# Expert weights loaded by GpSimd's queue instead of ScalarE's

### What is the reference?

```python
h = filtered_and_rotated(x) @ W_in + b_in          # 4096 tokens x 256
probs = softmax(h @ W_gate + b_gate)               # 8 experts
topv, topi = top_k(probs, 2)
route = topv / sum(topv)                           # two experts per token
mid = relu(h @ W1[e] + b1[e])                      # 256 -> 1024, float32
eout = mid @ W2[e] + b2[e]                         # 1024 -> 256
out = x + (sum over e of route * eout) @ W_out + b_out
```

### What was edited?

The loads of W1, W2 and the last bias of ranks 1 to 7 are issued by GpSimd. Rank 1's stand behind the gathers of the third and fourth tile; those of rank j+2 stand in GpSimd's order behind the scatter of the tile before, W1 in phase 1 and W2 with the bias in phase 2. Two new semaphores count them; rank 0's loads stay with SyncE.

```diff
@@ -234,6 +234,7 @@
         s_brow, s_b3f = sem("bias_rows_loaded"), sem("bias_copies_loaded")
         s_x = [sem(f"x_loaded{i}") for i in range(NG)]
         s_w1, s_w2 = sem("w1_loaded"), sem("w2_loaded")
+        s_w1p, s_w2p = sem("later_w1_loaded"), sem("later_w2_loaded")
 
         s_id = sem("identity_ready")
         s_mask = sem("mask_ready")
@@ -553,6 +554,18 @@
                     :, bass.ds(e, 1), :].rearrange("p e c -> p (e c)"),
                     cbits[:, 2, 1, j:j + 1].bitcast(f32).to_broadcast([P, KF]), ALU.mult).then_inc(s_tab, 1)
 
+            def load_w1(j):
+                e = pool.value_load(order_i[0:1, j:j + 1], min_val=0, max_val=E - 1)
+                pool.wait_ge(s_wl, 4 * j - 2)
+                pool.dma_start(raw1[:], W1[bass.ds(e, 1)].rearrange("e (p k) f -> p (e k) f", p=P)).then_inc(s_w1p, 16)
+
+            def load_w2(j):
+                e = pool.value_load(order_i[0:1, j:j + 1], min_val=0, max_val=E - 1)
+                pool.wait_ge(s_wl, 4 * j)
+                pool.dma_start(raw2[:], W2[bass.ds(e, 1)].rearrange("e (k p) f -> p (e k) f", p=P)).then_inc(s_w2p, 16)
+                pool.dma_start(b2b[:, j, :], b2[bass.ds(e, 1), :].rearrange("e d -> (e d)").partition_broadcast(P)
+                              ).then_inc(s_w2p, 16)
+
             def gather(a):
                 for h in range(halves(a)):
                     at = src[:, 1, a * H + h:a * H + h + 1]
@@ -586,6 +599,14 @@
                     table(rank_of(a) + 1)
                 if a:
                     scatter(a - 1)
+                else:
+                    load_w1(1)
+                    load_w2(1)
+                if a < NBIG and rank_of(a) + 2 < E:
+                    if a and phase(a) == 1:
+                        load_w1(rank_of(a) + 2)
+                    if a and phase(a) == 2:
+                        load_w2(rank_of(a) + 2)
             scatter(NTILE - 1)
 
             for i in range(NS - 2):
@@ -624,12 +645,12 @@
                              scale=sx[:, 0:1].bitcast(f32)).then_inc(s_zc, 1)
 
             def w1_squares(j):
-                act.wait_ge(s_w1, 16 * (j + 1))
+                act.wait_ge(s_w1p if j else s_w1, 16 * max(j, 1))
                 s.activation(w1s[:, j, 0].rearrange("p k f -> p (k f)"), raw1.rearrange("p k f -> p (k f)"),
                              ACT.Square, accum_out=wss[:, 0:1]).then_inc(s_sq1, 1)
 
             def w2_squares(j):
-                act.wait_ge(s_w2, 32 * (j + 1))
+                act.wait_ge(s_w2p if j else s_w2, 32 * max(j, 1))
                 s.activation(w2s[:, j, 0].rearrange("p k f -> p (k f)"), raw2.rearrange("p k f -> p (k f)"),
                              ACT.Square, accum_out=wss[:, 1:2]).then_inc(s_sq2, 1)
 
@@ -638,18 +659,6 @@
                 act.wait_ge(s_s, j + 1)
                 raw, high, _, scale = quarter(j, i)
                 s.activation(high, raw, ACT.Copy, scale=scale).then_inc(s_wh, 1)
-
-            def load_w1(j):
-                e = act.value_load(order_i[0:1, j:j + 1], min_val=0, max_val=E - 1)
-                act.wait_ge(s_wl, 4 * j - 2)
-                act.dma_start(raw1[:], W1[bass.ds(e, 1)].rearrange("e (p k) f -> p (e k) f", p=P)).then_inc(s_w1, 16)
-
-            def load_w2(j):
-                e = act.value_load(order_i[0:1, j:j + 1], min_val=0, max_val=E - 1)
-                act.wait_ge(s_wl, 4 * j)
-                act.dma_start(raw2[:], W2[bass.ds(e, 1)].rearrange("e (k p) f -> p (e k) f", p=P)).then_inc(s_w2, 16)
-                act.dma_start(b2b[:, j, :], b2[bass.ds(e, 1), :].rearrange("e d -> (e d)").partition_broadcast(P)
-                              ).then_inc(s_w2, 16)
 
             def copy_logits(g):
                 act.wait_ge(s_lgp, g + 1)
@@ -725,16 +734,9 @@
                     if 0 < phase(v) < 3:
                         for i in range(2):
                             piece(j + 1, 2 * (phase(v) - 1) + i)
-                    if phase(v) == 1 and j + 2 < E:
-                        load_w1(j + 2)
-                    if phase(v) == 2 and j + 2 < E:
-                        load_w2(j + 2)
 
             for v in range(NSTEP):
                 step(v)
-                if v == 0:
-                    load_w1(1)
-                    load_w2(1)
 
             def copy_mix(i, par):
                 act.wait_ge(s_zp, i + 1)
```

### Where does the old version spend its time?

How to read it: one execution, slowest core, us unless ns; L and a number is a source line. 1 busy time by engine, 2 the same in 40 slices (tenths; PEclk the granted TensorE clock), 3 DMA queues, 4 the chain that set the end, 5 groups by cost and what they waited for, 6 DMA issues and landing times.

```text
span 505.6 us, 14538 instructions
## 1 busy us (share of the span) xinstructions
PE 493.3 (98%) x4658; PEld 434.7 (86%) x4659; DVE 381.6 (75%) x742; ACT 284.6 (56%) x576; POOL 220.1 (44%) x264
## 2 busy tenths in 40 slices
PE   8889999799999999999999999999999999999997
PEld 8556787688888888888888888889999999998886
DVE  4789988577787778877788777765777887854775
ACT  3533544655765558655576555435778788780321
POOL 4500016037646386463864637535644453321121
PEclk9999999999999999999999999999999999999999
DMA  6406534746555466554665543333445455133983
GB/s 222 167 2 198 186 136 122 231 123 216 169 178 178 123 200 179 177 177 125 193 181 176 176 123 90 112 96 103 131 140 165 132 133 147 34 116 124 410 351 136
DMA packets 75812, 80.62 MB, mean 159 GB/s; under 512 B 42983, under 2 KB 61740, under 8 KB 74732
## 3 DMA queue, kind: packets, MB, share of 16 engines
q1 hardware_dynamic: 56912, 41.44, 26.6%
q0 software_dynamic: 7936, 22.29, 13.4%
q10 hardware_dynamic: 10908, 16.17, 10.1%
HBM read 53.40 MB, written 26.48 MB: 158 GB/s over the span
## 4 chain that ended last, share of the span: by engine, by line
PE 91%; DMA 4%; POOL 1%; ACT 1%; DVE 1%; issue 1%; SPq 0%; DVEq 0%; POOLq 0%
PE bank L1399 25%; PE bank L1386 11%; PE bank L1325 8%; PE bank L1327 8%; PE bank L1326 8%; PE bank L1218 6%; PE bank L1455 5%; PE bank L1374 4%; PE bank L1372 4%; PE bank L1373 4%; DMA gq<-rows_by_slot 2%; PE bank L1177 1%; PE bank L1465 1%; PE bank L1188 1%; POOL region L559 1%; PE bank L1215 1%
## 5 line engine op out<-in xcount | busy, mean ns | idle before, releaser
L713 ACT ACTIVATE region<-bank,b1p,cbits 128x256 f32<-128x256 f32 (+1 forms) x368 | 164.0, 521 | 117.5 <-POOL b1p L552 36.3
L567 POOL DMA_INDIRECT y_by_choice<-region,dst x71 | 88.5, 1246 | 157.9 <-DVE region L1063 141.2
L1399 PE MATMUL bank<-w2s,region 128*128 x1200 | 135.1, 273 | 0.0
L1399 PEld LDWEIGHTS bank<-w2s,region 128*128 128x128 f16 x1200 | 117.3, 98 | 13.7
L1094 DVE TENSOR_TENSOR region<-region 128x512 f16<-128x512 f32 (+1 forms) x184 | 103.5, 572 | 29.3 <-ACT region L697 25.9
L1325 PE MATMUL bank<-region,w1s 128*128 128x256 f16 x384 | 105.4, 275 | 3.6 <-DVE region L1100 3.1
L559 POOL DMA_INDIRECT region<-z_by_token,src x71 | 73.3, 1032 | 74.6 <-DVE src L1020 50.5
L1327 PE MATMUL bank<-region,w1s 128*128 128x256 f16 x384 | 105.5, 275 | 0.0
L1326 PE MATMUL bank<-region,w1s 128*128 128x256 f16 x384 | 105.5, 275 | 0.0
L1090 DVE CAST region<-region 128x512 f16<-128x512 f32 x100 | 46.8, 468 | 42.8 <-ACT region L713 41.5
L1386 PE MATMUL bank<-w2s,region 128*128 x504 | 58.5, 273 | 0.1
(11 more groups left out here) (267 smaller groups left out, 647.6 us busy)
## 6 DMA issues: line engine op xcount, KB each, us to landing
region<-in_L_ffn_W ACTq DMA_DIRECT2D x14, 1024.0 KB, 6.0
rows_by_slot<-region SPq DMA_DIRECT2D x33, 256.0 KB
gq<-rows_by_slot SPq DMA_DIRECT2D x132, 64.0 KB
w1s<-y_by_choice SPq DMA_DIRECT2D x12, 512.0 KB, 11.5
w1s<-in_x SPq DMA_DIRECT2D x8, 512.0 KB, 8.3
z_by_token<-w1s SPq DMA_DIRECT2D x16, 256.0 KB, 2.1
region<-in_L_ffn_W SPq DMA_DIRECT2D x2, 1024.0 KB, 6.1
region<-in_x SPq DMA_DIRECT2D x8, 256.0 KB, 3.8
```

Source lines behind the costliest of these rows:

```text
L567: g.indirect_dma_start(out=ybuf, out_offset=bass.IndirectOffsetOnAxis(ap=at, axis=0), in_=ysb[:, a % 2, h, :], in_offset=None).then_inc(s_ ...
L713: m = s.activation(midf[:, b, c * n:(c + 1) * n], FB[b][:, c * n:(c + 1) * n], ACT.Relu, bias=b1p[:, bass.ds(r, 1), f:f + 1].rearrange("p ...
L1399: last = mm(YB[par][:, h * D:(h + 1) * D], mids[:, par, l, b, c * TS + h * P:c * TS + (h + 1) * P], w2_at(e, w, f), start=(f == 0 and l == ...
```

### What were the times without the change?

| what | before |
|---|---|
| median of three runs | 507.9 us (507.14 to 508.46) |
| profiled execution, its time | 507.38 us |
| its span in the trace | 505.6 us |
| granted TensorE clock | 0.997 of full speed |
| TensorE busy, share of the span | 493.3 us, 98% |
| TensorE busy from 100 to 353 us | 253.00 of 253.00 us |
| VectorE, ScalarE, GpSimd busy | 381.6, 284.6, 220.1 us |
| W1 or W2 load, issue to landing, median of 14 | 6.0 us |
| last bias load, issue to landing, median of 7 | 6.3 us |
| ScalarE waiting for GpSimd's table | 36.3 us in 7 waits |
| rows of the third tile read back from memory | 9.16 us (88.19 to 97.35) |

### What was expected?

The prediction took TensorE to bound the kernel from 100 to 353 us. Six stalls of 4.7 us, 28 us, added to 507.9 gave 536 us, between 522 and 553, with chance 0.91 of slower.

### Did it help?

The kernel now needs 4.0% more time.

The kernel takes 526.3 us where the kernel before, in the runs beside it, takes 506.6: the ratio is 1.040, 95% interval 1.036 to 1.043. The profiled execution took 525.75 us, its span is 524.1 us.

What follows compares the result with a forecast made beforehand.

Steps and rivals of the forecast that it cites:

- Nothing taken from ScalarE (the issues and their waits) lies on TensorE's path: TensorE's gapless matmuls, 100 to 353 us: taking two short issues and their waits from ScalarE was to leave this path untouched.
- W1's issue on GpSimd moves everything behind it, W2 too, by 0.8 us: GpSimd's queue: W1, a plain issue of 0.54 us and 0.3 between two, was to shift everything behind by 0.8 us.
- W2 starts 6.4 us later and costs 1.3 us more to write: 7.7: W2 behind table and both scatters: start at 129.0 us instead of 122.62, writing 1.3 us above ScalarE's own issue.
- The margin is 3.0 us: Between the end of W2's squares and TensorE's norm product: 2.6 us, plus 0.4 because the bias lands before the squares begin.
- The stall is 4.7 us and repeats in six experts: TensorE's norm product: 6.4 + 1.3 - 3.0 = 4.7 us per expert, for six W2 loads (ranks 2 to 7), 28 us.
- The way to a faster kernel: Third tile's write-and-read-back, now 9.2 us, comes some 3 us earlier; later loads land within the margin: 505 us; chance of faster 0.04.

### Why was the prediction right in direction and range, and too high in size?

The prediction was 536 us, 28 above the kernel before, in a range of 522 to 553. The change took 526.3 us, 19.8 us above the kernel before in the runs beside it. The main cause is the one that it named: W2's load stands late, behind the table and both scatters of GpSimd, so ScalarE's squares of W2 end after TensorE has reached the norm product that sums them. The number that shows it: with no weight load on GpSimd, and only ScalarE's issue of W2 moved to the same late point, the kernel took 520.9 us against 506.1, and TensorE waited 10.7 us in six waits at that product, against 10.8 in six with the change.

- *Nothing taken from ScalarE (the issues and their waits) lies on TensorE's path.* Right for W1: with its load alone moved to GpSimd the norm products of successive experts stood 31.58 us apart, as before (one 31.81). W2's issue was never taken from ScalarE without being late.
- *W1's issue on GpSimd moves everything behind it, W2 too, by 0.8 us.* It moved the gathers, not the table. With W1 alone on GpSimd the gathers began 0.7 to 0.8 us later, but the table's last operation 21.7 us after the norm product (21.4 in one expert), where it was 21.4 to 21.6 before: the table's instructions took about 0.7 us less in all. With the change it began at 21.4 to 22.8, and with W2 alone on GpSimd at 21.4 to 22.6. W2 alone on GpSimd cost the whole loss, 525.6 us against 505.3.
- *W2 starts 6.4 us later and costs 1.3 us more to write: 7.7.* This is the term that was sized wrongly: the bias, which the squares wait for and which lands after W2, landed 5.3 us later than before in the mean of the six experts. Counted from the norm product W2 started at 24.5 us in the first expert and at 25.2 to 26.8 in the others, where it was 19.8 to 19.9: 4.8 to 6.9 later, 5.8 in the mean. In the first expert the second scatter took 0.99 us and not 1.50, and W2 followed it with no pause. Writing W2's 1,024 rows took GpSimd 0.98 us, against 0.40 for ScalarE's issue: 0.6 more, not 1.3. And the bias landed 5.6 us after its issue in the median, not 6.3.
- *The margin is 3.0 us.* About right, it was 2.6. (The time that was read as the norm product's, 134.78, is 0.16 us after the first of its two instructions began.) In every stalled expert of the change the squares began 30.8 to 33.2 us after one norm product and the next came 2.1 to 2.2 us after that, so a start up to 29.5 would have cost nothing; they began at 27.3 to 27.5 before, and the bias was there at about 26.9, so 29.5 - 26.9 = 2.6.
- *The stall is 4.7 us and repeats in six experts, since TensorE's delay also delays the scatters ahead of W2.* It repeats, and for the reason given, one step further back: the two scatters right ahead of W2 waited for nothing, but the scatter ahead of the table, on which all behind it hangs, waited 8.6 to 9.9 us for rows that follow TensorE's results, in each of the five experts after the first stall (6.4 before). The size is 1.2 to 3.8 us, about 2.7 in the mean (5.3 - 2.6), 16.5 in all. Of these, 11.4 us are TensorE's idle time and 5.1 are longer busy time for the same matmuls, a part that the prediction did not have; 3.8 of the 5.1 lie in the two stretches where the granted clock fell.
- *The sum has no term for the closing* (what follows VectorE's last operation). GpSimd's closing drain, its last instruction, took 7.34 us where it had taken 4.40, and the span ends 4.3 us after VectorE's last operation instead of 2.2. That is 2.1 us. With W1 alone on GpSimd the closing was 4.2 us (509.7 us against 505.3 in all), with the two new semaphores alone 2.2 (505.4 against 506.1).
- *The way to a faster kernel: slow writing of W2 at the start brings the third tile in earlier, and later loads land within the margin.* It did not come about. The read-back of the third tile's rows took 9.62 us, and 9.16 before, beside loads that started at 86.3 and 87.3 us, and the later loads landed past the margin.

Two things stay open. Moving W2 ahead of the scatters on GpSimd brought the time to 515.7 us and not to 505 to 510; there W2 started at 23.2 to 24.8 us after the norm product and the bias took up to 7.6 us to land, and what slowed it was not tried. And with W2 at about the same late place on ScalarE's queue the loss is 14.8 us, on GpSimd's 19.8: the closing explains 2.1 of the 5.0 between them, and 1.2 lie in the loop of six experts; no run tells the remainder from the scatter of the executions.

### What carries over to other kernels?

A load that costs its issuer under a microsecond is placed by what stands ahead of it in the issuer's order, not by what it costs: look up when the consumer's consumer needs it, here the norm product behind the squares, and add issue, landing and the work in between. A queue that waits for TensorE's results (the scatters) turns one late load into a delay in every round. And when a transfer moves to another engine, look at that engine's closing too: here it cost about 2 us once, whether 7 or 21 loads had moved.

### What did the runs show of the hardware that had not been expected?

- After a wait of 1.3 to 2.3 us TensorE's granted clock fell in some stretches and not in others. After the waits that ended at 168.67 (1.94 us) and at 238.16 (2.29 us) it was 0.62 and 0.64 of 2.4 GHz over the next 4.4 us, so mostly at 1.2 GHz; after those that ended at 203.64 (1.45 us) and 273.51 (1.89 us) it was 1.00 (start and end of the stretch, its length; busy time and count of TensorE, its weight loads, VectorE, ScalarE and GpSimd; then granted clock, DMA share, GB/s):

```profile
168.85:173.30 4.45, 4.45 (x28) 3.35 (x28) 3.73 (x7) 2.51 (x6) 1.17 (x2) 0.62 0.56 151
203.80:209.00 5.20, 4.96 (x46) 4.21 (x46) 4.46 (x8) 3.55 (x8) 1.69 (x2) 1.00 0.51 129
238.40:242.80 4.40, 4.40 (x28) 3.40 (x29) 3.62 (x6) 2.45 (x6) 0.97 (x1) 0.64 0.57 157
273.70:279.00 5.30, 5.09 (x47) 4.33 (x47) 4.54 (x9) 3.53 (x8) 1.22 (x2) 1.00 0.52 150
```

  Each fall lasted 3.4 us in the trace's clock records and made 1.5 us of extra busy time (33.5 against 32.0); the wait at the end of the stretch was shorter than the one ahead of it (1.45 after 1.94 us, 1.89 after 2.29), and the stretch took 35.0 and 35.4 us where the others after a wait took 34.1 to 34.5. The length of the wait alone does not decide. In the kernels with W2 alone on GpSimd, with ScalarE as late as the change, and with W2 ahead of the scatters, the clock fell in the same way after waits of 2.07, 2.03 and 2.06 us, and did not after waits of 2.12 and 2.63 us.
- GpSimd writes a plain 1 MB load in 0.59 us when it has 128 rows of 8 KB and in 0.98 us when it has 1,024 rows of 1 KB: eight times the rows cost 0.4 us more. The Trainium skill, "DMA: Bandwidth & Descriptors", section "Anatomy of one DMA — SWDGE (gpsimd) path", says that many descriptors can be emitted before their cost shows; here 896 more rows did show, by those 0.4 us, which is little.
- GpSimd's closing drain took 4.4 us in every kernel whose weight loads all came from the other queues, and 6.85 to 7.34 us in every kernel with 7 to 21 of them on GpSimd's, the last of them more than 200 us before the end; it did not grow with their number.
